# A sixth group of the shared expert ahead of the slot tiles, and two accumulating transfers in each product step behind them

## The edit

`EARLY` goes from 5 to 6: six groups run ahead of the slot tiles and two behind them. The marks, which number the routed tokens, are written so that there are still five of them; the waits that belong to a mark are left out in the sixth group, and the step that finds the tiles' experts stays in the fifth group. Behind the slot tiles GpSimd issues two accumulating transfers ahead of each step's low part instead of one. The order of the sums (`SUM_ORDER`), the split of low parts between VectorE and GpSimd (`lo_on_dve`) and the waits of slot tiles on the early groups follow `EARLY`.

```diff
-        EARLY = 5
+        EARLY = 6
         ROUTES = {g: tuple(r for r in (2 * g + 1, 2 * g + 2) if r < GROUPS) for g in range(GROUPS)}
-        MARKS = [(0,)] + [ROUTES[g] for g in range(EARLY - 1)]
+        MARKS = [(0,)] + [r for r in ROUTES.values() if r]
...
                     hidden_lo(g, m)
                     if m in (2, 3):
-                        for r in ROUTES[g + 1][m - 2:m - 1]:
+                        for r in ROUTES.get(g + 1, ())[m - 2:m - 1]:
                             rstd_of(r)
-                    if m == 3:
+                    if m == 3 and g <= LAST_MARK:
                         pool.wait_ge(slots_ok, g + 1)
                         todo += batch_rows(g)
...
             for g in range(EARLY, GROUPS):
                 for m in range(SH_M):
-                    for n in sums[0:1]:
+                    for n in sums[0:2]:
                         add_parts(*n)
-                    sums = sums[1:]
+                    sums = sums[2:]
                     hidden_lo(g, m)
...
-            for g in range(LAST_MARK):
-                shared(g)
-            shared(LAST_MARK, (lambda: None, lambda: None, lambda: None, find_tiles))
+            for g in range(EARLY):
+                shared(g, (lambda: None, lambda: None, lambda: None, find_tiles) if g == LAST_MARK else ())
```

## The computation

```python
shared = jnp.einsum('ti,hi->th', jax.nn.silu(x @ sh_gate_w.T) * (x @ sh_up_w.T), sh_down_w)   # width 704
probs = jax.nn.softmax(x @ router_weight.T); top_v, top_i = jax.lax.top_k(probs, 2)           # 8 experts
combine = (jax.nn.one_hot(top_i, 8) * (top_v / top_v.sum(-1, keepdims=True))[..., None]).sum(1)
for e in range(8):
    gate, up = split(x @ gate_up_proj[e].T)                                                  # width 176
    out = out + silu(gate) * up @ down_proj[e].T * combine[:, e:e + 1]
out = out + jax.nn.sigmoid(x @ shared_gate_w.T) * shared
```

## The kernel as it stood

| what | value |
|---|---|
| time, median of 3 runs | 1726.46 us (1722.46 to 1733.49) |
| profiled execution: its own time | 1718.03 us |
| profiled execution: span | 1716.2 us |
| mean granted TensorE clock | 0.968 |
| TensorE busy (PE) | 1519.0 us, 89% of the span |
| VectorE, ScalarE, GpSimd busy (DVE, ACT, POOL) | 1157.8, 861.9, 842.6 us |
| moved by DMA | 97.98 MB, mean 57 GB/s |

### Its profile

One profiled execution on the slowest core, in us unless ns is written; L12 is line 12 of the kernel. 1 busy time (PEld: TensorE's weight loads), 2 busy tenths in 40 slices (PEclk: granted clock), 3 DMA queues, 4 the chain that ended last, 5 costly groups with the idle time before them and its releaser, 6 DMA issues. The chain is left out here.

```text
span 1716.2 us, 41748 instructions
## 1 busy us (share of the span) xinstructions
PE 1519.0 (89%) x14015; PEld 887.4 (52%) x14015; DVE 1157.8 (67%) x2465; ACT 861.9 (50%) x1733; POOL 842.6 (49%) x958
## 2 busy tenths in 40 slices
PE   6999999989899999984898989988896996799998
PEld 3565656566565656561344434433343564566655
DVE  6757475756747574735888878887876884566643
ACT  4434434352534344342777777776774531455531
POOL 1342424251423424247576767766753677244463
PEclk9999999999999999995999999999998999899999
DMA  6000000000000000002323332233210122433288
GB/s 227 1 1 1 1 0 0 0 0 0 0 0 0 0 0 0 1 19 75 97 75 104 94 103 83 87 106 92 74 55 13 58 82 90 118 117 121 77 138 173
DMA packets 57643, 97.98 MB, mean 57 GB/s; under 512 B 7904, under 2 KB 42720, under 8 KB 57536
## 3 DMA queue, kind: packets, MB, share of 16 engines
q1 hardware_dynamic: 41216, 69.10, 13.8%
q0 software_dynamic: 15312, 27.44, 6.3%
q10 hardware_dynamic: 1024, 0.26, 0.1%
HBM read 69.09 MB, written 27.56 MB: 56 GB/s over the span
## 5 line engine op out<-in xcount | busy, mean ns | idle before, releaser
L956 DVE TENSOR_REDUCE b_mx<-b_bank 128x2 f32<-128x512 f32 x512 | 339.7, 689 | 88.0 <-PE b_bank L1027 84.4
L926 ACT ACTIVATE b_pr<-b_bank 128x512 f32<-128x512 f32 x512 | 292.8, 596 | 128.0 <-PE b_bank L1042 123.2
L233 POOL TENSOR_TENSOR a_at<-a_a,a_at 128x512 f16<-128x512 f32 x128 | 146.1, 1162 | 238.0 <-ACT a_at L321 238.0
L1027 PE MATMUL b_bank<-b_kst,b_yst 32*128 32x256 f16 x1024 | 167.1, 279 | 73.6 <-DVE b_mx L956 28.2
L406 DVE TENSOR_TENSOR a_qcs<-a_bank,a_tabq 128x512 f32<-128x512 f32 x256 | 162.8, 683 | 91.9 <-PE a_bank L107 91.8
L1042 PE MATMUL b_bank<-b_yst,b_kst 32*128 32x256 f16 x1024 | 166.7, 277 | 0.0
L1056 PE MATMUL b_bank<-b_pr,b_vst 128*32 128x256 f32 x2048 | 166.4, 397 | 0.3 <-ACT b_num L912 0.3
L105 PE MATMUL a_bank<-a_wh,a_at 128*128 128x256 f16 x512 | 140.1, 274 | 8.3 <-POOL a_at L233 8.2
L107 PE MATMUL a_bank<-a_wh,a_at 128*128 128x256 f16 x512 | 139.6, 273 | 0.0
L106 PE MATMUL a_bank<-a_wl,a_at 128*128 128x256 f16 x512 | 139.6, 273 | 0.0
L1027 PEld LDWEIGHTS b_bank<-b_kst,b_yst 32*128 32x128 f16 x1024 | 53.6, 92 | 164.3 <-issue 64.7
(11 more groups left out here) (210 smaller groups left out, 3752.6 us busy)
## 6 DMA issues: line engine op xcount, KB each, us to landing
b_c<-in_ctxS SPq DMA_DIRECT2D x32, 512.0 KB, 6.6
b_y<-y_rows SPq DMA_DIRECT2D x128, 96.0 KB
c_z<-z_slots SPq DMA_DIRECT2D x71, 132.0 KB
x_res<-y_parts POOLq DMA_DIRECT2D x16, 512.0 KB, 6.4
b_wst<-in_wC SPq DMA_DIRECT2D x14, 512.0 KB, 7.2
a_at<-in_wA SPq DMA_DIRECT2D x10, 512.0 KB, 7.1
x_res<-in_x SPq DMA_DIRECT2D x8, 512.0 KB, 9.0
y_rows<-b_y SPq DMA_DIRECT2D x32, 128.0 KB
```

What stands on the lines that cost most here:

```text
L233: nc.gpsimd.tensor_tensor(head_cols(aTl, kv, p), pair_cols(a32[:, p % 2]), head_cols(aTh, kv, p), ALU.subtract).then_inc(a_lo, 1)
L926: nc.scalar.activation(pr[:, 4 * (t % 2) + ORDER[k], :], B[3 + TURN[t % 2][k]][:, :], ACT.Exp, scale=1.0 / (S_Y * S_C * float(np.sqrt(XD)) ...
L956: nc.vector.tensor_reduce(out=mx[:, t % 4, k::XJ].unsqueeze(2), in_=B[k % 2][:, :].rearrange("p (t l) -> p t l", t=2), axis=AX.X, op=ALU.m ...
L1027: ins = nc.tensor.matmul(B[k % 2][:, q * Q:(q + 1) * Q], yst[rows, r, h, q * P:(q + 1) * P], kst[rows, r, h * Q:(h + 1) * Q], start=True, ...
```

## On the chip

Run time went up by 1.0%.

The changed kernel takes 1742.03 us (median of 7 runs, 1737.68 to 1745.76), the kernel before 1727.58 us (7 runs): ratio 1.0104, 95% interval 1.0075 to 1.0133. It is slower by about 1%, or 13 to 23 us. The ratio is the one on record; the two medians alone differ by 14.5 us, a ratio of 1.0084, which lies in the same interval. The profiled execution of it has a span of 1740.2 us.

What follows compares the result with a forecast made beforehand. The prediction took GpSimd's padding sends to bound the wait ahead of the slot tiles and full transfers to bound the tail. +18 - 12 = +6 us on 1726 gave 1732 us, range 1721 to 1744.

Steps and rivals of the forecast that it cites:

- Idle time that is moved, not filled: Ahead of the slot tiles: padding sends wait for group 5's last low part, first slot tile at 1484 instead of 1466, about 18 us later.
- The transfers' floor of about 66 us in the tail: Behind the slot tiles: sums 45 us, stores 13 us, start 4 us, last landing 4 us; tail not much under 66 us.
- the only way to a gain: In the tail: transfers overlap better than in the trace before; a tail of 57 us gives 1723 us.
- It gives back 12 us: In the tail: 78 us for three groups falls to about 66 us with two, set by full transfers.
- The strongest way to a loss: Two sums a step delay low parts and products; tail shrinks 2 us only, 1743 us; slower by over 1% had 0.15.

## Afterwards

### Why the prediction was right in the head and wrong in the tail

The changed kernel is slower because the sixth group of the shared expert lengthened the stretch ahead of the slot tiles by 17.7 us and gave nothing back in the tail, the stretch from the last issue of a slot tile's result rows to the end. In front, the loading of slot tiles waits for padding sends that now queue behind the group's work: 10.1 of the 17.7 us. In the tail, the moved group saves 7.5 us (70.0 instead of 77.5 us with one sum a step), and the second sum a step took them back. A sum here is one of GpSimd's transfers that add `y_parts` to the residual; a low part, behind the slot tiles also GpSimd's work, is what the half-precision copy of a hidden tile leaves over. The forecast was +18 us in front, -12 us behind, +6 in sum (1732 us). Measured were 1742.03 us, a ratio of 1.0104 (1.0075 to 1.0133).

- **Idle time that is moved, not filled: right, in mechanism and size.** The forecast was that GpSimd's eight padding sends, on which the loading of slot tiles waits, would queue behind the last low part of the sixth group, and the first slot tile would come 18 us later. Between group 4's last low part and the first result rows lie 52.6 us instead of 34.9. TensorE still waits 9.4 us for the first slot tile, 14.6 before. With the padding sends alone moved ahead of those low parts the wait is gone and this stretch is 42.5 us: 10.1 us are the place in the queue, 7.6 us the group's own products, about 22 us put into a wait of 14.6.
- **The transfers' floor of about 66 us in the tail: near right for sums that wait in pairs, no floor beyond that.** The forecast was 45 us of sums and 13 us of stores, with 4 us of start and 4 us of last landing. With all late low parts on VectorE, so that nothing but sums and stores ends the kernel, the tail is 68.1 us: 3.0 us to the first sum, 58.4 us until the last store that waits for a sum, 6.7 us to the end. That 58.4 us meets 45 + 13 so closely is in part luck, for only five of the eight stores lie in them. With about four sums under way instead of two the tail was 62.8 us: better overlap, which the forecast had named as the only way to a gain, does go below its floor.
- **"It gives back 12 us": the step that failed.** It took that floor for the tail's length, and so assumed that the products could run beside the sums. In this kernel they can't: each low part of a product step stands in GpSimd's program behind two sums, a sum waits for an earlier one to land, and the next products need the buffer that the low part frees. VectorE's second half of a step (`c_hs`) waited 29.5 us for low parts in the changed tail and 0.4 us before; TensorE was empty for most of 1695 to 1705. The last sum went out 22.6 us before the end, with five low parts and the last down products still behind it. The tail stayed at 77.5 us.
- **What the runs put in its place.** With one sum a step again and the sixth group still in front the tail is 70.0 us, and sums end it; with two a step and the late low parts on VectorE it is 68.1. Two sums a step in the kernel before, without the sixth group, lengthen the tail from 77.5 to 99.3 us and the time by a ratio of 1.012 (1.0073 to 1.0166). So the moved group was worth -7.5 us in the tail, and the second sum a step took 7.5 us back.
- **The strongest way to a loss was named, with the right size (1743 us), and given too small a chance.** The prediction said that two sums a step could hold GpSimd back so that the products come late; it priced the tail's gain at 2 us then and held 1 in 7 for slower by over 1%. The evidence to raise that was in the trace of before: even at one sum a step, five of the sixteen issues waited for earlier sums, 7.9 us in all, and every low part stood behind them. With two a step in the kernel before they waited 18.9 us, and `c_hs` for low parts 27.3 us.

With both places in the queue mended (padding sends forward, late low parts on VectorE) the kernel is level with the one before, ratio 0.9989 (0.9969 to 1.0010), with 6.5 us more in front and 9.9 us less behind. That the two sums of one group are not to be sent at once, and not from another engine's queue, is what the Trainium skill says (DMA: Bandwidth & Descriptors, section Rules for kernel authors: accumulating transfers are issued from GpSimd, and one that shares bytes with an earlier access is to wait for its semaphore). No run here leaves that wait out; they show only its price.

### What to carry to other kernels

When work is put ahead of a wait, look first at what ends the wait: if its instructions stand behind the new work on some in-order engine, the wait moves along with the work. An engine that both issues waiting transfers and computes a link of the product chain turns a transfer's wait into a stall of the products; issuing more of them per step hardly made them go sooner here (50 and 52 us from the first to the last of sixteen with two a step, 52 and 55 us with one), it put more waiting in front of each link. A floor worked out from transfer rates is the length of a stretch only if nothing else depends on the queue in which the transfers wait.

### What was not expected of the hardware

Sums with about four in flight instead of two landed more slowly each (median 11.4 against 7.2 us) yet sixteen were done in 53.2 instead of 58.4 us (with all late low parts on VectorE in both kernels), although the share of the DMA engines was already 1.00 as a mean over the tail with two in flight (1.07 with four): a share of 1 did not mean that no more could be had. These are the two tails as one stretch each (busy by engine, granted clock, share, GB/s), two in flight and then four:

```profile
1671.09:1739.20 68.11, 47.14 (x275) 27.66 (x272) 27.91 (x46) 13.60 (x24) 21.83 (x17) 0.85 1.00 188
```

```profile
1667.00:1729.80 62.80, 44.63 (x276) 26.71 (x273) 27.91 (x46) 13.59 (x24) 21.72 (x17) 0.91 1.07 203
```

And stretches of the same code ahead of the change end up to 25 us apart in the traces of these kernels, on more than one chip (group 4's last low part from 1429.8 to 1455.0 us; 1442.4 to 1455.0 in four traces of one chip), as much as the whole effect; the lengths of stretches behind it repeat within about 2 us where their code is the same.
